# Feed-forward with routed experts: first expert rows transposed inside the last down products, last expert down products behind the third shared block's first piece, one projection placed earlier

## The diff under test

Four places of TensorE's order are changed, and the other engines' programs follow.

- The transposes of the first expert tile's rows go ahead of the last of the four down products of the first pair's last unit.
- The transposes of the second tile's rows go between the gate and the up products of the first tile, and the counts of the first expert are read ahead of the transposes of its hidden values.
- The down products of the last expert tile go behind the first piece of the third shared block; the wait for its store moves with them.
- The projection of batch 1's first half of channels goes from step 1 of the attention to just ahead of it.

```diff
-            def gate_up(which, before, l, j, g):
+            def gate_up(which, before, l, j, g, behind_first=None):
...
                         last.then_inc(done, 1)
-
-            def down(which, before, n, l, blk):
+                    if i == 0 and behind_first is not None:
+                        behind_first()
+
+            def down(which, before, n, l, blk, between=None):
                 pieces = [i for i, piece in enumerate(PIECES[which]) if piece[0] == l]
                 if l % NG == 0:
                     pe.wait_ge(dn_lo_ok, 1 + blk + l // NG + 1)
                 pe.wait_ge(hlo_ok, 1 + before + pieces[-1] + 1)
                 for tt in range(TPG):
+                    if tt == TPG - 1 and between is not None:
+                        between()
                     y = l * TPG + tt
                     pe.wait_ge(acc_ok, 1 + YT * n + max(y - 1, 0))
                     o = Y_BANK[y % 2][:, :]
...
                     if at == 1 and ahead_:
-                        if next_bi == 1:
-                            pe.wait_ge(x_in[0], 16 * (half + 1))
-                            pe.wait_ge(v_ok, 1 + 2 * next_b)
                         if next_bi == 2:
                             for g in range(1, NG):
                                 pe.wait_ge(x_in[g], 16 * (half + 1))
                         pe.wait_ge(rr_ok, 1 + UPB * (before_b + 1))
                         if next_bi >= 2:
                             project_split(half, next_bi, 0)
-                        else:
-                            project(next_bi, 0)
                     if at == 2 and ahead_:
                         pe.wait_ge(qT_done, 1 + DC * next_b + 1)
                         if next_bi >= 2:
@@ -772,6 +771,9 @@
                 step_of(0, 0, False, True)
                 for n in range(2):
                     values(half * BH, n, (M_BANK, C_BANK)[n])
+                pe.wait_ge(x_in[0], 16 * (half + 1))
+                pe.wait_ge(v_ok, 1 + 2 * half * BH + 1)
+                project(1, 0)
...
-                def pair(which, blk):
+                def pair(which, blk, between=None, behind_first=None):
...
-                        gate_up(which, before, l, l // NG, l % NG)
...
-                    down(which, before, n, UNITS - 1, blk)
-
-                pair(0, half * NBLK)
-
...
-                def gate_up_rows(s, j):
+                def gate_up_rows(s, j, between=None):
...
                         last.then_inc(done, 1)
+                        if between is not None and o_bank is EG_BANK:
+                            between()
...
                 blk0 = half * NBLK + 2
-                begin = first_tile(pe, 0)
-                rows_transposed(begin + half)
+                read = []
+
+                def first_rows():
+                    read.append(first_tile(pe, 0))
+                    rows_transposed(read[0] + half)
+
+                pair(0, half * NBLK, first_rows)
+                begin = read[0]
                 pe.wait_ge(gu_lo_ok, 1 + blk0 + 1)
-                gate_up_rows(begin, 0)
-                rows_transposed(begin + half + 1)
+                gate_up_rows(begin, 0, lambda: rows_transposed(begin + half + 1))
+                count0, after0 = tile_count(pe, 0), first_tile(pe, 1)
                 hidden_transposed(begin)
                 pe.wait_ge(acc_ok, 1 + YT * (SPAIRS * half + 1))
                 pe.sem_inc(passed[0], 1)
 
-                def experts(i, later):
+                def experts(i, later, begin, n, after):
                     for j in range(2):
                         e = 2 * i + j
-                        begin, n = first_tile(pe, e), tile_count(pe, e)
-                        after = first_tile(pe, e + 1)
+                        if e > 0:
+                            begin, n = first_tile(pe, e), tile_count(pe, e)
+                            after = first_tile(pe, e + 1)
                         pe.wait_ge(dn_lo_ok, 1 + blk0 + e + 1)
                         pe.sem_inc(passed[0], 1)
                         with pe.Fori(1, n) as q:
@@ -900,13 +908,13 @@
                         if later or j == 0:
                             pe.wait_ge(gu_lo_ok, 1 + blk0 + e + 2)
                             expert_tile(tile(after, 0), 1 - j, j)
-                        else:
-                            down_before(tile(after, 0), j)
 
                 for i in range(EPAIRS - 1):
-                    experts(i, True)
-                experts(EPAIRS - 1, False)
-                pair(1, half * NBLK + E + 2)
+                    experts(i, True, begin, count0, after0)
+                experts(EPAIRS - 1, False, begin, count0, after0)
+                end = first_tile(pe, E)
+                pe.wait_ge(em_done, 1 + end)
+                pair(1, half * NBLK + E + 2, None, lambda: down_before(tile(end, 0), 1))
...
+                        if which == 1 and i == 1:
+                            act.wait_ge(ye_out, 16 + 16 * first_tile(act, E))
+                            act.sem_inc(passed[4], 1)
...
                 experts(EPAIRS - 1, False)
-                act.wait_ge(ye_out, 16 + 16 * first_tile(act, E))
-                act.sem_inc(passed[4], 1)
                 pair(1, lambda j: (1, LATE * half + E - 1 + j))
...
-            def accumulate(n, l, finished=None):
+            def accumulate(n, l, finished=None, between=None):
                 for tt in range(TPG):
+                    if tt == TPG - 1 and between is not None:
+                        between()
                     y = l * TPG + tt
...
+                        if i == 0 and which == 1:
+                            result_before(tile(first_tile(dve, E), 0))
...
+                    accumulate(n, UNITS - 1, finished, between)
...
                 begin = first_tile(dve, 0)
-                rows_low(begin + half)
+                pair(0, half * NBLK, lambda: rows_low(begin + half))
                 split_dn_low(blk0, 0)
                 hidden_rows(begin)
                 rows_low(begin + half + 1)
...
-                        else:
-                            result_before(tile(after, 0))
```

More of the change, by code:

```diff
@@ L823, in pair @@
                             pe.wait_ge(gu_lo_ok, 1 + blk + l // NG + 1)
-                        gate_up(which, before, l, l // NG, l % NG)
+                        gate_up(which, before, l, l // NG, l % NG, behind_first)
                         if l == UNITS - 1 and which == 1 and half < HALVES - 1:
@@ L832, in pair @@
                         project(0, 1, C_BANK)
-                    down(which, before, n, UNITS - 1, blk)
-                pair(0, half * NBLK)
+                    down(which, before, n, UNITS - 1, blk, between)
                 def rows_transposed(x):
@@ L1352, in combine, with pair @@
                                                        ALU.mult, ALU.add).then_inc(fin, 1)
-                def pair(which, blk):
+                def pair(which, blk, between=None):
                     n, before = half * SPAIRS + which, CHT * half + which * len(PIECES[0])
@@ L1377, in pair @@
                         q_scaled((half + 1) * BH, 0)
-                    accumulate(n, UNITS - 1, finished)
-                pair(0, half * NBLK)
+                    accumulate(n, UNITS - 1, finished, between)
                 def rows_low(x):
```

## The program it belongs to

```python
xt = transpose(x, (0, 2, 1)); q = xt @ Wq.T              # 8 heads of 32
logits = (scale * q k^T * cmask + (1 - cmask) * NEG) * rmask   # k = v = q
y = transpose((softmax(logits) @ q) @ Wo.T)              # (16, 256, 512)
# feed-forward on 4096 rows of 512
probs = softmax(y @ W_router.T); rw, sel = top_k(probs, 2)     # 8 experts
shared = (silu(y @ Wg) * (y @ Wu)) @ Ws_down * sigmoid(y @ W_sgate.T)   # inner 1408
expert_e = (silu(y @ We_g) * (y @ We_u)) @ We_down             # inner 352
out = x + shared + sum of rw * expert over the 2 picked
```

## The kernel as it stood

| | |
|---|---|
| measured time, median of 3 | 1987.04 us |
| profiled execution, own time | 1986.27 us |
| its span | 1984.4 us |
| TensorE matmul busy | 1936.9 us (98%) |
| VectorE busy | 1123.1 us (57%) |
| ScalarE busy | 923.5 us (47%) |
| GpSimd busy | 400.6 us (20%) |
| TensorE's share of the chain that ended last | 87% |

### Profiler output for the unedited kernel

The page is one execution under the profiler, slowest core; times in us unless marked ns, Lnnn a source line. Parts: engine busy times, 40 slices in busy tenths (PEclk is TensorE's granted clock), DMA queues, the critical chain, the costliest instruction groups (busy, mean ns, idle before and its releaser), DMA issues.

```text
span 1984.4 us, 37034 instructions
## 1 busy us (share of the span) xinstructions
PE 1936.9 (98%) x12828; PEld 1531.8 (77%) x12828; DVE 1123.1 (57%) x2309; ACT 923.5 (47%) x2034; POOL 400.6 (20%) x503
## 2 busy tenths in 40 slices
PE   7999999999999999999999999999999999999999
PEld 4666666788879999888766666667888899998887
DVE  5877887533344446534578788865333444564345
ACT  6888887421123334311179888974211233342111
POOL 4333420240000001021333334203300000011121
PEclk9999999999999999999999999999999999999999
DMA  6112200331122345412330000013300233463123
GB/s 187 44 44 65 65 2 33 107 131 35 36 71 93 129 134 185 143 52 61 127 118 7 7 13 7 2 33 121 142 16 30 81 112 129 133 213 97 38 69 127
DMA packets 87499, 160.68 MB, mean 81 GB/s; under 512 B 6713, under 2 KB 38457, under 8 KB 87346
## 3 DMA queue, kind: packets, MB, share of 16 engines
q1 hardware_dynamic: 66434, 86.44, 13.6%
q0 software_dynamic: 20640, 71.71, 11.1%
q10 hardware_dynamic: 272, 0.52, 0.1%
HBM read 101.50 MB, written 57.15 MB: 80 GB/s over the span
## 4 chain that ended last, share of the span: by engine, by line
PE 87%; ACT 6%; issue 3%; DVE 3%; DMA 1%; DVEq 0%; SPq 0%; ACTq 0%; POOL 0%; POOLq 0%
PE bank L611 9%; PE bank L662 8%; PE bank L664 8%; PE bank L663 8%; PE bank L598 5%; PE bank L851 5%; PE bank L853 5%; PE bank L852 5%; PE bank L679 4%; PE bank L628 4%; PE bank L681 4%; PE bank L680 4%; ACT probs L951 3%; PE bank L870 2%; PE bank L872 2%
## 5 line engine op out<-in xcount | busy, mean ns | idle before, releaser
L951 ACT ACTIVATE probs<-lneg,nmax 128x512 f32<-128x512 f32 x512 | 364.8, 720 | 41.1 <-PE bank L611 32.5
L1165 DVE CUSTOM_DVE_ANT_0 lneg<-bank,bias 128x512 f32<-128x512 f32 x512 | 325.4, 685 | 47.6 <-PE bank L598 39.1
L611 PEld LDWEIGHTS bank<-ident,probs 128*128 128x128 f32 x2048 | 220.2, 141 | 102.0 <-ACT probs L951 58.6
L987 ACT ACTIVATE hid<-bank 128x512 f32<-128x512 f32 x88 | 52.4, 598 | 498.5 <-PE bank L664 485.2
L611 PE MATMUL bank<-ident,probs 128*128 128x128 f32 x2048 | 280.0, 280 | 1.5 <-DVE pT L1173 1.5
L662 PE MATMUL bank<-xt_hi,gu_hi 128*128 128x512 f32 x704 | 278.4, 395 | 0.0
L664 PE MATMUL bank<-xt_hi,gu_lo 128*128 128x512 f32 x704 | 278.1, 395 | 0.0
L663 PE MATMUL bank<-xt_lo,gu_hi 128*128 128x512 f32 x704 | 278.0, 395 | 0.0
L1213 DVE TENSOR_TENSOR hid<-bank,hid 128x512 f32<-128x512 f32 x88 | 60.9, 692 | 308.6 <-PE bank L664 299.3
L851 PE MATMUL bank<-gu_hi,xe_hi 128*128 128x352 f32 x584 | 195.0, 334 | 9.7 <-issue 5.9
L1173 DVE COPY pT<-bank 128x512 f32<-128x512 f32 x256 | 164.6, 685 | 51.1 <-PE bank L611 51.1
(11 more groups left out here) (170 smaller groups left out, 3266.9 us busy)
## 6 DMA issues: line engine op xcount, KB each, us to landing
raw_gu<-in_L_ffn_We_gate_up POOLq DMA_DIRECT2D x28, 704.0 KB, 5.7
xin<-rows SPq DMA_DIRECT2D x75, 256.0 KB, 2.7
rows<-ye SPq DMA_DIRECT2D x73, 256.0 KB, 2.0
rows<-filler SPq DMA_DIRECT2D x7, 1792.0 KB, 8.8
raw_dn<-in_L_ffn_We_down POOLq DMA_DIRECT2D x14, 512.0 KB, 4.4
out<-acc SPq DMA_DIRECT2D x7, 1024.0 KB, 4.5
acc<-in_x SPq DMA_DIRECT2D x6, 1024.0 KB, 7.9
raw_gu<-in_L_ffn_Ws_gate_up SPq DMA_DIRECT2D x8, 768.0 KB, 5.3
```

The lines of the kernel that those rows point to most:

```text
L611: last = nc.tensor.transpose(T_BANK[r % 2][:, k * P:(k + 1) * P], probs[:, r, k * P:(k + 1) * P], ident[:, :])
L951: nc.scalar.activation(probs[:, r, :], lneg[:, r, :], ACT.Exp, bias=nmax[:, n:n + 1], scale=-1.0, accum_out=rsum[:, n:n + 1]).then_inc(e_d ...
L1165: nc.vector.tensor_tensor_reduce(out=lneg[:, r, :], in0=S_BANK[r][:, :], in1=bias[:, s % TC, :], scale=-1.0, scalar=BIG, op0=ALU.add, op1= ...
```

## Forecast, written ahead of the run

TensorE, busy for 98% of the span, was taken as the bound. Gains of 3.1 + 2.4 + 1.5 + 1.8 + 2.2 = 11.0 us, less about 2 for new gaps, left 9 us: 1978.0 us, between 1973.5 and 1983.0.

## Timing with the edit

Run time went down by 0.75%.

The changed kernel took 1972.11 us, the median of 4 executions (1971.55 to 1974.15), against 1987.03 us (1986.80 to 1988.07) of the kernel before. The ratio is 0.9925, with a 95% interval of 0.9910 to 0.9941. That is 14.9 us less, where 9 were forecast.

What follows compares the result with a forecast made beforehand.

Steps and rivals of the forecast that it cites:

- new gaps: Reads in the middle of the down products and the order of ScalarE's work may cost about 2 us.
- the end of the experts: TensorE's 2.6 us wait for ht_lo: third block's first piece can start, last tile number's read partly replaces it; 1.8 us gained.
- the attention starts: The projection fits into two waits for nmax near 3 us; 0.7 us gained in the first half, 1.5 in the second.
- the expert starts: Start of the experts, both halves: 3.1 us for the xe_lo wait, 2.4 before the second tile, 1.5 for slower matmuls.
- the change can pay only where TensorE stands idle: Whole kernel: TensorE is busy for 98% of the span and its work stays the same, so only idle places can gain.
- the clock at the expert starts: After the second tile's gap, 352-column matmuls take 0.49 us instead of 0.32; 1.5 us counted if gaps cause it.
- 3.1 us for the wait: Start of the experts: a down product of about 2 us covers the split, so nearly all 3.1 us go.
- the gap behind it: The 1.94 us gap before the second expert tile: earlier transposes and count reads take 1.2 us off per half, 2.4 in all.
- strongest way to end slower: Last expert tile's later store holds ScalarE and TensorE about 5 us per half, other gains near 5, giving 1992 us.

## Afterwards

### Why the prediction was wrong

The change gained 14.9 us, and 9 were forecast (1978.0 us, at least 1973.5; it came to 1972.11). The direction was right, and so were the places where time was to be gained. What failed is the size of two terms of the sum: about 2 us were taken off for new gaps, of which no net loss came, and the end of the experts was counted at 1.8 us and gained 3.5. These are 3.7 of the 5.3 us by which the spans fell further than forecast; the rest is 1.1 us in the loops over the tiles, 0.75 at the attention starts and 0.4 at the expert starts, less 0.7 at the start of the kernel.

The main cause of the gain is that TensorE, busy for 98% of the span, no longer stands idle at the start of the experts, at their end and at the start of each attention. The waits that the change aimed at fell from 6.8 us (row maxima of the scores), 3.1 (low part of the expert rows), 2.6 (low part of the last hidden values) and 5.9 ("issue") to 2.3, 0.6, 0 and 1.4 us. TensorE's idle time fell by 10.8 us. A second cause comes on top: behind such gaps TensorE ran part of its work at the lower of its two clocks (granted clock 0.86 over 12 us at the first expert start and 0.93 over 25 us at the second attention start), and in the changed kernel both are 1.00. TensorE's busy time fell by 3.5 us for the same 12,828 matmuls, and two slow stretches of 1.5 and 1.7 us account for most of that. The forecast said that the change can pay only where TensorE stands idle, and counted the clock at the expert starts alone, at 1.5 us.

Point by point:

- **No net loss came from new gaps.** The forecast took about 2 us off the sum for reads in the middle of the down products and for the order of ScalarE's work. This is the step that failed most clearly. The transposes inside the down products, with the read ahead of them, leave no idle time on either side. New waits did come, 1.1 us for the values, 0.9 for the probabilities and 0.9 more for the hidden rows, but they stand inside the stretches at the attention and expert starts, whose gains of 2.95 and 7.4 us are counted with them and still reach what was forecast for these places, 2.2 and 7.0 us.
- **The end of the experts was undersized.** The forecast counted 1.8 us, because the read of the last tile number was thought to take the wait's place in part. From the last transpose on the two halves gained 1.6 and 1.9 us, together 3.5. The third block now starts 0.25 us behind the last transpose, so the read is hidden. With this part alone the kernel took 1985.05 us against 1987.28, and its timeline shows 1.58 us less there in each half. The other 0.36 us of the second half go with a wait of 0.53 us for the accumulated sums near the end of the kernel, which is 0.15 us with this part alone and gone with the full change.
- **The expert starts were sized well.** The forecast counted 3.1 us for the wait, 2.4 for the gap behind it and 1.5 for the clock, 7.0 in all. The timelines show 7.4. With this part alone the kernel took 6.4 us less. The terms held as well: the waits of 1.49 and 1.57 us for the low part of the rows are gone, the two gaps ahead of the second tile fell from 2.2 to 1.0 us, 1.2 as forecast, and the slow stretch was 1.5 us in the profiled execution. (The 0.32 us of a 352-column matmul, which the forecast set against 0.49, is in none of its rows, but it is what the trace has at full clock.) With the first rows moved alone, and one of the three reads with them, each half gained 2.3 of 2.9 us beside the slow stretch; the second tile's transposes and the other reads gave 0.6.
- **The attention starts gained 2.95 us, and 2.2 were forecast,** and 1.7 of it is the clock. A kernel that computes the projection twice, once uselessly in the gap, took 2.8 us less than the kernel before (interval 1.0 to 4.6), and its second attention start became 1.7 us shorter. The real move made it 2.0 us shorter. So the work that left the crowded step is worth about 0.3 us there, and the filled gap 1.7. The forecast counted 1.5 us for that half and read the projection's duration there, 3.39 us against 1.88 in the first half, but named no cause for it; the lower clock is that cause, since the same projection takes 1.88 us once the gap ahead of it is filled. In the first half 0.7 us were forecast and 0.92 came. Of these 0.4 also come with the projection put back, so the move itself gave 0.5 there. ScalarE is full there, as forecast: it is busy for 24.99 of 25 us at the second attention start of the changed kernel.
- **About 1.1 us came in the loop over the tiles,** 0.7 in the first half and 0.4 in the second, and was not forecast. Almost all tiles take 6.70 us in both kernels; the time went at a few borders between experts, the largest a step of 7.13 us that became 6.68. The kernel with the first rows alone shows 6.68 us at the same border, though it changes nothing there. The kernel with the useless projection, which leaves the experts as they were, has its first loop 0.6 us shorter and its second 0.2 us longer than before, so part of the 1.1 us may be no effect of the change. What decides it is open.
- **The start of the kernel took 0.7 us more** in the profiled execution, at a load that the change doesn't touch, which the sum of 14.3 us has to carry. The six other kernels take 0.1 to 1.0 us more there than the kernel before, so this is scatter between profiles as far as is known.

The forecast's strongest way to end slower, the late store of the last expert tile holding ScalarE and then TensorE, did not come about: TensorE shows no idle time between the last hidden transposes of the experts and the end of the third block's first pieces.

The five terms come to 7.4 + 3.5 + 2.95 + 1.1 - 0.7 = 14.25 us, the difference of the spans to within rounding. The three parts run alone gained 3.6, 6.4 and 2.2 us, 12.2 in all, with intervals of about 2 us to either side each, so the medians don't show whether the parts add up exactly. Putting the projection back into the full change cost 4.8 us by the medians and 3.3 by the spans.

The Trainium skill, "TensorE: Matmul & The Clock Gate", section "Why this matters for your kernels", advises against long idle gaps between bursts of matmuls because they bring the clock down to half rate. The kernel with the useless projection agrees: the granted clock over 1000 to 1025 us went from 0.93 to 1.00 with the gap of 3.44 us filled. Here shorter gaps, of 1.5, 0.3 and 1.9 us one after another, were followed by a slow stretch too, in some profiles and not in others.

### What to carry to other kernels

On an engine that is busy for 98% of the span, list its few waits by place and look for work that is already ready there; here 18.4 us of waits in four rows became 4.3. Count what stands behind a gap as well as the gap: if the same matmul shape is longer there than elsewhere, filling the gap returns that too, and even a useless matmul in the gap can. A register read behind a long run of matmuls without idle time cost nothing here, inside the down products and at the end of the experts. Three reads behind a burst of three transposes that had itself waited stood in a gap of 1.94 us, and with one of them moved away 0.6 us of it went. So put reads where the engine still has work queued.

### What the runs showed of the hardware

The slow stretches are not fixed to a kernel. At the second attention start, where TensorE idles for 3.44 us, all five profiles with the projection in its old place and nothing in the gap show a granted clock of 0.86 to 0.93 over 1000 to 1025 us, and the three with the gap filled show 1.00. At the first attention start, with a gap of 2.4 to 2.9 us, one of five had a slow stretch. At the expert starts, with gaps of 1.5, 0.3 and 1.9 us one after another, it varies: three of the four profiles with all these gaps had a slow stretch at the first start and two of the four at the second, and none of the three with the gaps filled had one. In a slow stretch the 352-column matmuls follow each other at 0.29 us instead of 0.16; that is the lower of the two clock levels, 1.2 instead of 2.4 GHz.

The executions of the kernel before differ by up to 4.7 us, and their mean time rises as the mean granted clock falls. Among the 20 executions at 0.997 the times still reach from 1986.41 to 1989.14 us. Mean granted clock over the execution against time:

| kernel | clock | executions | mean time, us |
|---|---|---|---|
| before | 0.999 | 1 | 1984.45 |
| before | 0.998 | 4 | 1986.12 |
| before | 0.997 | 20 | 1987.60 |
| before | 0.996 | 3 | 1988.32 |
| changed | 1.000 | 3 | 1971.92 |
| changed | 0.999 | 1 | 1974.15 |

At 0.999 the two kernels stand 10.3 us apart, with one execution each. So of the 14.9 us between the medians roughly 11 are filled gaps and the rest is clock, an estimate from this table and from the profiled executions, where the idle time fell by 10.8 us and the two slow stretches cost 1.5 and 1.7 us.
